# Local attention scores as 64-row, 64-column matmuls, one for each head and block of 64 tokens

## The chip, the cores and the metric

The kernel runs on the eight cores of one Trainium2 chip. Each core computes its own tokens from a window of 384 tokens and nothing passes between cores. The metric is the device time of the slowest core in microseconds (us). TensorE is called PE below (PEld is its weight loads), VectorE DVE, ScalarE ACT, GpSimd POOL and SyncE SP.

## What is computed

Two sequences of 512 tokens x 128 pass a gated wide cross attention, a gated mixture of experts, a gated narrow cross attention and then a gated stack of six local attention layers with gated MLPs. The change touches only the last part, of which this is the core for one layer:

```
def local_attention(q, k, v):            # b, h, n, d; windows of 32 tokens
    ...
    mask = (it < jb) | (it > jb + w) | (jb == -1)
    sim = jnp.einsum('bhwie,bhwje->bhwij', bq, bk2) * QK_SCALE
    sim = jnp.where(mask, -jnp.finfo(sim.dtype).max, sim)
    attn = jax.nn.softmax(sim, -1)
    out = jnp.einsum('bhwij,bhwje->bhwie', attn, bv2)

def attn_layer(x, Wqkv, qs, ksc, Wo):    # 16 heads of 64
    qkv = x @ Wqkv
    ...
    q = l2norm(q) * qs
    k = l2norm(k) * ksc
    ...                                  # rotary factors on q and k
    return out @ Wo

for i in range(DEPTH):                   # 6
    x = attn_layer(shift_tokens(x), ...) + x
    x = ffn_layer(shift_tokens(x), ...) + x
```

Each query sees itself and the 32 keys before it, so a block of 64 queries needs 96 keys.

## The kernel before

`local_stage` works through a list of 14 units (`UNITS`), one for each layer and tile of 128 tokens that is still needed. Thirteen of them are whole, that is they compute attention and the MLP; one (unit 3) computes keys and values only. Nine whole units (1, 2, 4, 5, 6, 7, 9, 11 and 13) attend with both blocks of 64 tokens, and four (0, 8, 10, 12) with the late block alone. Below they are "both-block units" and "late units".

The order on every engine is written out by hand in its function `step(this, next)`: while one unit (`this`) does its softmax, its output projection and its MLP, the next one (`next`) goes through shift, projections of q, k and v in four pieces, rotation, norms and transposes. All engines queue in that fixed order, and semaphores with counts tie them together. PSUM has two banks each for projections (`QK`), scores (`SC`), transposes (`TR`) and the rest (`MX`).

The scores of a unit come in groups of 128 x 384, four in a both-block unit and two in a late unit. Group g lies in `SC[g % 2]`. A group is four matmuls on the whole array. `qT` is laid out block-diagonally with zeros: 128 rows are the two heads of a pair and 128 columns are the 64 tokens of a block for the first head and then for the second. So a group's 128 rows of scores are two heads x 64 tokens, and its four parts of 96 keys are two pairs x two blocks. Ahead of them one bf16 matmul of the identity with `band16` writes the mask. Each group waits for its bank:

```
            if g < 2:
                need(pe, attn_copied, 2 * WHOLES[i] - 1 + g)
            else:
                pe.wait_ge(exp_done, q - 1)
```

Group 2 waits until the exponentials of group 0 have left their bank, group 3 until those of group 1 have.

For each group DVE takes the row maximum (`row_max`, L1453) and multiplies it by the rows' query norm factor (`bias_rows`, L1460); ACT computes four exponentials with that factor as scale and the product as bias (`exp`, L1269, an ACTIVATE and a read of the sum each); DVE inverts the sums (`invert`, L1465); POOL scales the probabilities (`normalise_probs`, L1628); PE transposes them (L1094) and ACT copies them out (L1284). `attend` (L1108) then is 32 matmuls (64 records in the trace) of 96 rows and 64 columns. On ACT the order is exp 0, `shift_x` of the next unit, exp 1, exp 2, `square(next, 0)`, exp 3, `square(next, 1)`; DVE has `row_max(2)` ahead of `invert(0)`, `row_max(3)` ahead of `invert(1)` and `invert(2)`, then `keep_keys` and the rotations (`rotate_cos` L1377, `rotate_sin` L1383) of the next unit.

ACT moves each piece of q into its block-diagonal place with two copies of 64 rows (`copy_head`, L1241), and DVE spreads the query norm factors to rows with four small copies (`place_factors`, L1433). A step ends with the MLP: `gate_rows` (L1144), `up_rows` (L1151), `gelu` (L1311), `hidden` (L1506), `down` (L1159) and `new_x` (L1514).

## Time and profile before

| | |
|---|---|
| Median of three runs | 519.04 us (515.59 to 519.40) |
| Profiled execution, span of its slowest core | 513.1 us |
| Profiled execution, spans of the eight cores | 502.9 to 513.1 us |
| PE busy in the span | 373.7 us, 73% |
| DVE busy | 338.4 us, 66% |
| ACT busy | 301.8 us, 59% |
| POOL busy | 163.4 us, 32% |
| The local stage | from 141 us of the span to its end |

The profiled execution has no time of its own beside its span; the span lies 2.5 us under the fastest of the timed runs and 5.9 us under their median, which takes in what a launch has around the first and last instruction. Busy shares are averages over stages with different limits, and a busy engine need not be the one that is waited for. The steps of the local stage repeat almost exactly, so one of them can be read closely and multiplied.

### The profile page before, as it was taken

How to read it: one execution, taken by the hardware profiler on the slowest of the kernel's cores; microseconds unless marked ns; L12 is line 12 of the kernel's file. 1: busy time of each engine (PE TensorE's matmuls, PEld its weight loads, DVE VectorE, ACT ScalarE, POOL GpSimd, SP SyncE). 2: the span in 40 equal slices, each digit the busy share in tenths (PEclk: the TensorE clock that was granted, in tenths of full speed). 3: DMA queues.
4: the chain of work that ended last, by engine and by line, in shares of the span. 5: the costliest groups of instructions: out<-in, count | busy, mean ns of one | idle time of the engine just before them, and what ended most of it. 6: DMA issues, size and time to landing. Idle time of an engine off the chain costs nothing. (4 is left out here: it accounts for less than half of the span.)

```text
span 513.1 us, 8363 instructions; the slowest of 8 cores (502.9 to 513.1 us)
## 1 busy us (share of the span) xinstructions
PE 373.7 (73%) x2662; PEld 274.6 (54%) x2662; DVE 338.4 (66%) x1040; ACT 301.8 (59%) x801; POOL 163.4 (32%) x194
## 2 busy tenths in 40 slices
PE   1981049779458778775698888888688888887884
PEld 1871025748315566652566665656465656655663
DVE  2470054766466969676669797979788887979513
ACT  1240017125227596963687878787778758884761
POOL 0030030013433526251253535353426342635020
PEclk9986558979878999999789999999999989998765
DMA  5258970000000020500202033202220402010200
GB/s 164 76 142 229 278 241 2 0 1 1 1 1 31 1 63 1 186 1 28 62 2 63 2 74 139 63 3 80 101 63 1 151 31 63 1 33 0 62 1 9
DMA packets 18854, 31.43 MB, mean 61 GB/s; under 512 B 5680, under 2 KB 12987, under 8 KB 18043
## 3 DMA queue, kind: packets, MB, share of 16 engines
q1 hardware_dynamic: 18811, 30.90, 20.2%
q8 instruction: 22, 0.36, 0.3%
q14 instruction: 21, 0.17, 0.1%
HBM read 22.14 MB, written 0.10 MB: 43 GB/s over the span
## 5 line engine op out<-in xcount | busy, mean ns | idle before, releaser
L1614 POOL TENSOR_TENSOR heads<-kept,turned 128x512 f32<-128x512 f32 x54 | 68.5, 1270 | 49.9 <-DVE turned L1383 48.0
L1628 POOL TENSOR_TENSOR probs<-probs,rowinv 128x384 f32<-128x384 f32 x44 | 36.8, 844 | 136.9 <-DVE rowinv L1465 136.9
L1269 ACT ACTIVATE probs<-bank,exp_bias,q_factor 128x96 f32<-128x96 f32 x176 | 73.4, 431 | 3.4 <-DVE exp_bias L1460 2.8
L1038 PE MATMUL bank<-wqkv,xs 128*128 128x512 f32 x108 | 62.7, 668 | 12.1 <-DVE turned L1383 6.0
L1060 PEld LDWEIGHTS bank<-ident,heads 128*128 128x128 f32 x216 | 27.5, 151 | 40.0 <-DVE heads L1441 23.8
L1453 DVE TENSOR_REDUCE neg_max<-bank 128x4 f32<-128x384 f32 x44 | 24.3, 552 | 37.0 <-PE bank L1081 37.0
L1060 PE MATMUL bank<-ident,heads 128*128 128x128 f32 x216 | 34.0, 295 | 19.8 <-DVE heads L1441 19.8
L1081 PEld LDWEIGHTS bank<-kT,qT 128*128 128x128 f32 x352 | 46.8, 198 | 0.5 <-issue 0.3
L1081 PE MATMUL bank<-kT,qT 128*128 128x96 f32 x352 | 46.9, 278 | 0.0
L1260 ACT ACTIVATE squares<-bank 128x512 f32<-128x512 f32 x54 | 32.6, 605 | 23.9 <-PE bank L1038 23.9
L1377 DVE TENSOR_TENSOR kept<-bank,cos_l 128x512 f32<-128x512 f32 x54 | 36.8, 681 | 6.6 <-ACT squares L1260 5.9
L1383 DVE TENSOR_TENSOR turned<-bank,sin_l 128x512 f32<-128x512 f32 x54 | 36.7, 679 | 0.0
L1094 PEld LDWEIGHTS bank<-ident,probs 128*96 128x96 f32 x176 | 19.9, 136 | 29.9 <-POOL probs L1628 20.6
L1269 ACT ACTIVATION_READ_ACCUMULATOR probs<-bank,exp_bias,q_factor 128x1 f32 x176 | 35.7, 203 | 0.0
L1094 PE MATMUL bank<-ident,probs 128*96 128x128 f32 x176 | 28.2, 293 | 9.6 <-POOL probs L1628 7.6
L1044 PE MATMUL bank<-wqkv,xs 128*128 128x512 f32 x56 | 32.9, 676 | 0.0
L1241 ACT COPY qT<-bank 64x512 f32<-64x512 f32 x52 | 30.0, 577 | 1.0 <-PE bank L1060 0.7
L1236 ACT COPY kT<-bank 128x512 f32<-128x512 f32 x28 | 15.2, 588 | 25.0 <-PE bank L1060 25.0
L1278 ACT COPY v_raw<-bank 128x512 f32<-128x512 f32 x28 | 16.4, 587 | 22.3 <-PE bank L1044 22.0
L1038 PEld LDWEIGHTS bank<-wqkv,xs 128*128 128x128 f32 x108 | 17.5, 202 | 21.8 <-DVE turned L1383 11.7
L1118 PEld LDWEIGHTS bank<-wo,aT 128*128 128x128 f32 x208 | 25.1, 192 | 6.9 <-ACT aT L1290 4.9
L1118 PE MATMUL bank<-wo,aT 128*128 128x128 f32 x208 | 25.5, 276 | 1.4 <-ACT aT L1290 1.4
(204 smaller groups left out, 806.9 us busy)
## 6 DMA issues: line engine op xcount, KB each, us to landing
wqkv<-in_L_ffn_Wqkv SPq DMA_DIRECT2D x6, 1536.0 KB, 8.9
v_win<-v_raw SPq DMA_DIRECT2D x13, 384.0 KB, 3.9
v_win<-v_raw SPq DMA_DIRECT2D x9, 256.0 KB, 3.2
w<-in_L_ffn_W SPq DMA_DIRECT2D x6, 341.0 KB, 8.3
v_win<-v_raw SPq DMA_DIRECT2D x9, 128.0 KB, 3.4
w_ew<-in_L_ffn_ew SPq DMA_DIRECT2D x2, 512.0 KB, 4.9
w<-in_L_ffn_W SPq DMA_DIRECT2D x2, 384.0 KB
s_wk<-in_L_xattn_W_K SPq DMA_DIRECT2D x1, 512.0 KB, 8.5
```

The source lines that it names most:

```text
L1038: pe.matmul(QK[p % 2][:], xs[:, 0:P], wqkv[:, layer % 2, first:first + 512], start=True, stop=True).then_inc(qk_out, 1)
L1044: pe.matmul(QK[c][:], xs[:, 0:P], wqkv[:, UNITS[n][0] % 2, first:first + 512], start=True, stop=True).then_inc(v_out, 1)
L1060: ins = pe.transpose(TR[p % 2][:, P * k:P * k + P], heads[:, p, P * k:P * k + P], ident[:])
L1081: ins = pe.matmul(sc[:, KEYS * u:KEYS * u + KEYS], qT[:, pair, block, :], kT[:, pair, HALF * block:HALF * block + KEYS], start=False, stop ...
L1094: ins = pe.transpose(TR[g % 2][0:KEYS, P * u:P * u + P], probs[:, g, KEYS * u:KEYS * u + KEYS], ident[:])
L1118: ins = pe.matmul(MX[1][:, 0:D], aT[:, k, :], wo[:, UNITS[i][0], k, :], start=(k == 0), stop=(k == PAIRS - 1))
L1260: act.activation(squares[:, p, :], QK[p % 2][:], ACT.Square).then_inc(squared, 1)
L1269: ins = act.activation(probs[:, g, KEYS * u:KEYS * u + KEYS], SC[g % 2][:, KEYS * u:KEYS * u + KEYS], ACT.Exp, scale=q_factor[:, pair, blo ...
L1377: dve.tensor_tensor(by_head(kept[:, p, :]), by_head(QK[p % 2][:]), table, ALU.mult)
L1383: dve.tensor_tensor(halves(turned[:, p, :]), halves(QK[p % 2][:])[:, :, ::-1, :], table, ALU.mult)\
L1614: pool.tensor_tensor(heads[:, p, :], kept[:, p, :], turned[:, p, :], ALU.add).then_inc(joined, 1)
L1628: pool.tensor_tensor(p, p, r, ALU.mult).then_inc(probs_done, 1)
```

## The change

All q columns of a piece are now copied to `qT` in one go, without zeros. The scores of one head and one block are one matmul with 64 rows (the head's dimensions) and 64 columns (the block's tokens), so it uses a quarter of the array; two heads and two blocks give the four quarters. The 128 rows of a group in a both-block unit are now the unit's 128 tokens, and its four parts are four heads. A late unit has two heads of 64 tokens in its rows, as before. Since the two heads of a pair lie in different groups, groups are computed in twos: `scores(i, 0)` gives groups 0 and 1, `scores(i, 1)` groups 2 and 3. The second waits for both banks:

```
-            if g < 2:
-                need(pe, attn_copied, 2 * WHOLES[i] - 1 + g)
+            if o == 0:
+                need(pe, attn_copied, 2 * WHOLES[i])
             else:
-                pe.wait_ge(exp_done, q - 1)
...
+                pe.wait_ge(exp_done, GROUPS[i] + 2)
```

```
+        def score(i, g, u, pair, h, block, rows):
+            return pe.matmul(SC[g % 2][rows, KEYS * u:KEYS * u + KEYS],
+                             qT[HD * h:HD * h + HD, pair, HALF * block:HALF * block + HALF],
+                             kT[HD * h:HD * h + HD, pair, HALF * block:HALF * block + KEYS],
+                             start=False, stop=True, skip_group_check=True)
...
+            for g in range(2):
+                pe.matmul(SC[g][:, 0:G], ident16[:], seen, start=True, stop=False, skip_group_check=True)
+            if both:
+                for u in range(4):
+                    for h in range(2):
+                        for block in range(2):
+                            ins = score(i, 2 * o + h, u, 4 * o + u, h, block, slice(HALF * block, HALF * block + HALF))
+                        if u == 3:
+                            ins.then_inc(score_out, 1)
             else:
+                for odd in range(2):
+                    for u in range(4):
+                        for g in range(2):
+                            h = (g + odd) % 2
+                            ins = score(i, g, u, 4 * g + u, h, 1, slice(HALF * h, HALF * h + HALF))
+                            if odd == 1 and u == 3:
+                                ins.then_inc(score_out, 1)
```

The places in the written order, the copies and the factors:

```
         def step(this, next):
             if keys(next):
                 transpose_x(next)
-            if both_blocks(this):
-                scores(this, 2)
             if keys(next):
                 project_qk(next, 0)
             if both_blocks(this):
-                scores(this, 3)
+                scores(this, 1)
...
-            if whole(next):
+            if both_blocks(next):
                 scores(next, 0)
             if whole(this):
                 gate_rows(this)
                 up_rows(this)
-            if whole(next):
-                scores(next, 1)
+            if whole(next) and not both_blocks(next):
+                scores(next, 0)
...
-                for h in range(2):
-                    rows = slice(HD * h, HD * h + HD)
-                    src = TR[p % 2][rows, :].rearrange("p (k b t) -> p k b t", k=4, b=2)
-                    ins = act.copy(qT[rows, pairs, :, HALF * h:HALF * h + HALF], src)
...
+            act.copy(kT[:, pairs, WIN:WIN + P] if c >= 2 else qT[:, pairs, :], src).then_inc(head_copied, 1)
...
+            if whole(next) and not both_blocks(next):
                 place_factors(next)
```

In a both-block unit the rows are tokens, so the scale and bias of the exponentials come straight from `q_nf`, which now has two buffers, and `place_factors` stays for late units alone, with two copies in place of four. The mask is kept in two bf16 forms, `band_rows` and `band_late`, set up by three ACT copies in place of one. `attend` takes the same 32 matmuls in another order. DVE's and ACT's written orders are otherwise the same.

On PE, these rows stand where `this` is a both-block unit and its softmax begins, before the change (unit 9; L1025 is `transpose_x`, L1038 `project_qk`, L1079 the mask, L1081 the scores, L1094 the transposes of the probabilities):

```order
L1025 MATMUL bank<-ident,xn_all 128x128
L1079 MATMUL bank<-band,ident 128x384
L1081 MATMUL bank<-kT,qT 128x96 x4
L1038 MATMUL bank<-wqkv,xs 128x512
L1079 MATMUL bank<-band,ident 128x384
L1081 MATMUL bank<-kT,qT 128x96 x4
L1094 MATMUL bank<-ident,probs 96x128 x4
```

And after it, with L1033, L1046, L1089, L1072 and L1114 for the same five:

```order
L1033 MATMUL bank<-ident,xn_all 128x128
L1046 MATMUL bank<-wqkv,xs 128x512
L1089 MATMUL bank<-band_rows,ident 128x384 x2
L1072 MATMUL bank<-kT,qT 64x96 x16
L1114 MATMUL bank<-ident,probs 96x128 x4
```

The scores of group 2 have moved behind the first projection and stand with those of group 3.

At the end of a step whose next unit is a both-block unit, PE had, before (L1136 is `transpose_normed`, L1144 the gate rows, L1151 the up rows):

```order
L1136 MATMUL bank<-ident,xn 128x128
L1079 MATMUL bank<-band,ident 128x384
L1081 MATMUL bank<-kT,qT 128x96 x4
L1144 MATMUL bank<-xnT,w 128x128 x2
L1144 MATMUL bank<-xnT,w 85x128
L1151 MATMUL bank<-xnT,w 128x128 x2
L1151 MATMUL bank<-xnT,w 85x128
L1079 MATMUL bank<-band,ident 128x384
L1081 MATMUL bank<-kT,qT 128x96 x4
L1159 MATMUL bank<-w,hT 128x128 x3
```

And after (L1157, L1165, L1172 and L1180 are `transpose_normed`, gate, up and down):

```order
L1157 MATMUL bank<-ident,xn 128x128
L1089 MATMUL bank<-band_rows,ident 128x384 x2
L1072 MATMUL bank<-kT,qT 64x96 x16
L1165 MATMUL bank<-xnT,w 128x128 x2
L1165 MATMUL bank<-xnT,w 85x128
L1172 MATMUL bank<-xnT,w 128x128 x2
L1172 MATMUL bank<-xnT,w 85x128
L1180 MATMUL bank<-w,hT 128x128 x3
```

Both groups now stand ahead of the gate rows. Where the next unit is a late one, both stand behind the up rows instead.

## Rows read from the trace of the kernel before

**Rows 1.** Busy time by stretch; columns: length, PE, PEld, DVE, ACT, POOL, clock, DMA

```profile
core 4: us, PE busy (x) PEld busy (x) DVE busy (x) ACT busy (x) POOL busy (x), PEclk, DMA share, GB/s
307.74:333.56 25.82, 21.94 (x186) 16.25 (x186) 21.12 (x66) 21.34 (x62) 11.04 (x13) 1.00 0.30 102
359.37:382.50 23.13, 17.97 (x128) 12.64 (x128) 19.09 (x60) 16.86 (x44) 9.38 (x11) 1.00 0.26 87
```

**Rows 2.** Timeline, 310.4 to 313.8: start, duration, engine, line, operation, idle before

```profile
310.93 0.44 ACT L1269 ACTIVATE probs<-bank,exp_bias,q_factor 128x96 f32<-128x96 f32 x1
...
311.19 0.32 PE L1079 MATMUL bank<-band,ident 128*128 128x384 bf16 x1 [0.55 <-ACT probs L1269]
...
311.35 1.02 PE L1081 MATMUL bank<-kT,qT 128*128 128x96 f32 x8
...
312.21 0.60 PE L1094 MATMUL bank<-ident,probs 128*96 128x128 f32 x4
312.41 0.56 DVE L1453 TENSOR_REDUCE neg_max<-bank 128x4 f32<-128x384 f32 x1 [1.77 <-PE bank L1081]
...
312.56 0.62 ACT L1260 ACTIVATE squares<-bank 128x512 f32<-128x512 f32 x1
...
313.01 0.16 DVE L1460 TENSOR_TENSOR exp_bias<-neg_max,q_factor 128x4 f32<-128x4 f32 x1
...
313.20 0.43 ACT L1269 ACTIVATE probs<-bank,exp_bias,q_factor 128x96 f32<-128x96 f32 x1
...
313.49 0.68 DVE L1377 TENSOR_TENSOR kept<-bank,cos_l 128x512 f32<-128x512 f32 x1
```

**Rows 3.** Busy time of DVE alone, rest of that step

```profile
313.49:333.90 20.41, 19.25 (x57) 1.00 0.15 41
```

**Rows 4.** Timeline of PE around `attend` (L1108)

```profile
316.06 1.10 PE L1094 MATMUL bank<-ident,probs 128*96 128x128 f32 x8
317.08 2.08 PE L1108 MATMUL bank<-pT,v_win 96*64 96x64 f32 x64
319.10 1.12 PE L1038 MATMUL bank<-wqkv,xs 128*128 128x512 f32 x2
```

**Rows 5.** Timeline, end of that step (next unit both-block)

```profile
329.39 0.85 PE L1144 MATMUL bank<-xnT,w 128*128 128x128 f32 x6
...
330.29 0.87 ACT L1311 ACTIVATE gel<-bank,bias 128x128 f32<-128x128 f32 x3 [0.20 <-PE bank L1144]
331.18 1.28 ACT L1269 ACT_TABLE_LOAD   x1
332.47 0.43 ACT L1269 ACTIVATE probs<-bank,exp_bias,q_factor 128x96 f32<-128x96 f32 x1
...
330.66 0.71 DVE L1433 COPY q_factor<-q_nf 64x8 f32<-64x8 f32 x4
```

**Rows 6.** Timeline, end of a step whose next unit is late

```profile
354.39 0.46 ACT L1298 ACTIVATE xnT<-bank,ln_shift,ln_gain 128x128 f32<-128x128 f32 x1 [0.19 <-PE bank L1136]
...
358.30 0.43 ACT L1269 ACTIVATE probs<-bank,exp_bias,q_factor 128x96 f32<-128x96 f32 x1
...
355.22 0.86 PE L1144 MATMUL bank<-xnT,w 128*128 128x128 f32 x6
...
356.58 0.33 PE L1079 MATMUL bank<-band,ident 128*128 128x384 bf16 x1
```

**Rows 7.** Timeline of the last unit, scores of group 3 and what follows

```profile
486.37 0.48 PE L1079 MATMUL bank<-band,ident 128*128 128x384 bf16 x1 [0.25 <-ACT probs L1269]
486.64 1.86 PE L1081 MATMUL bank<-kT,qT 128*128 128x96 f32 x8
...
488.54 0.56 DVE L1453 TENSOR_REDUCE neg_max<-bank 128x4 f32<-128x384 f32 x1 [1.53 <-PE bank L1081]
```

**Rows 8.** Timeline of the first unit (a late one)

```profile
161.03 0.34 PE L1079 MATMUL bank<-band,ident 128*128 128x384 bf16 x1 [0.48 <-ACT qT L1241]
...
161.38 0.43 ACT L1269 ACTIVATE probs<-bank,exp_bias,q_factor 128x96 f32<-128x96 f32 x1 [0.41 <-DVE exp_bias L1460]
```

**Rows 9.** Groups by line: count, busy and mean, idle before

```profile
L1241 ACT COPY qT<-bank 64x512 f32<-64x512 f32 x52 | 30.0, 577 | 1.0 <-PE bank L1060 0.7
```

**Rows 10.** Busy time by stretch, columns as in Rows 1, a stretch at a lower clock

```profile
474.00:478.00 4.00, 4.00 (x10) 2.04 (x9) 3.45 (x17) 1.89 (x4) 0.46 (x1) 0.50 0.00 0
```

88 lines of the change are left out of this document (41 added, 47 removed).

## The prediction

> **What bounds the kernel now.** I read the steps of the local stage first, because the change touches nothing else. A step of a both-block unit takes 25.82 us, and in it PE is busy for 21.94 us, ACT for 21.34 and DVE for 21.12 [rows 1]; no engine is full, so the pace comes from a chain that runs over several of them. A late unit's step takes 23.13 us, 2.69 less. The timeline then shows where the chain runs. After exp 1 there is one place where everything hangs on PE: its mask matmul of group 3 starts at 311.19, the row maximum follows at 312.41, the bias at 313.01, exp 3 at 313.20 [rows 2]. DVE waited 1.77 us for that row maximum and has the rotations of the next unit queued behind it, from 313.49 on. From there DVE is busy for 19.25 of 20.41 us [rows 3]: it sets the pace to the end of the step, and all else in the step follows from when it gets going. What is to be seen in rows 2 is also what ACT does meanwhile. It doesn't wait: exp 2 starts at 310.93, before group 3 has scores at all, and `square(next, 0)` at 312.56. Group 2 was computed during exp 1, since it needed only the bank of group 0.
>
> **Part 1, the new wait (the largest term).** After the change groups 2 and 3 are computed together, after exp 1. What was hidden, the scores, row maximum and bias of group 2, now stands between exp 1 and exp 2. Queued behind it are, on ACT, exp 2, `square(next, 0)`, exp 3 and `square(next, 1)`, and on DVE `invert(0)`, row maximum 3, the inverts (`invert(2)` needs exp 2 itself) and then every rotation of the next unit.
> How long do the 16 small matmuls take? There is no such row; these are the nearest.
> - `attend` has 64 records of 96 rows x 64 columns from 317.08 until the next projection at 319.10, 0.0316 us each [rows 4].
> - The full-array scores take 8 records from 311.35 to 312.21, 0.107 us each [rows 2]. A quarter of that, if four quarters truly run abreast, is 0.027; a half, if only two do, is 0.053.
> - Scaling `attend` from 64 to 96 moving columns gives 0.047. Half of what `attend` takes, 0.016, is the lowest end.
> I take 0.032 for each of 32 records, nearest to `attend`, which already has matmuls of two column halves in turn, and because four quarters give more to overlap against 1.5 times the columns. So 32 x 0.032 = 1.02 us.
> The chain after the change: 0.26 us from 310.93 to the start on PE, as now; two masks, 2 x 0.16 (311.19 to 311.35) = 0.32; 1.02; 0.20 for the last one to finish and DVE to start (312.21 to 312.41); 0.79 from row maximum to exponential (312.41 to 313.20). That is 2.59 us, and exp 2 starts that much later than it did. Then exp 2 with 1.63 us and the square with 0.64, as now, put exp 3 at 2.59 + 2.27 = 4.86 after the point where it used to start at 313.20 - 310.93 = 2.27: again 2.59 later. `square(next, 1)` is 2.59 later, `rotate_cos(next, 0)` 2.3 later, and the second sum of squares, which needs that square, the full 2.59. DVE's gaps after 313.49 are 1.16 us in all, in many pieces, so I credit none. Eight both-block units with a next unit: 8 x 2.59 = 20.7.
> The last unit has no next one, and runs here at a lower clock: masks 0.27 us each, and 32 records I put at 0.056 (half the array's rate ratio to the others), 1.8. Row maximum 2 comes at 486.37 + 0.54 + 1.8 + 0.25 = 488.96 where row maximum 3 came at 488.54 [rows 7], and one exponential group (1.65) more is to come after it: 0.4 + 1.65 = 2.1. Part 1 is 22.8 us; with records of 0.016 it is 18, of 0.053 some 29.
>
> A rule of the Trainium skill speaks to the lowest end: "TensorEngine Tiling (Array Packing)", Performance Considerations, puts about 60 cycles of overhead on each matmul whatever its size, and warns against tiling what is already small. At the full 2.4 GHz that would be 0.025 us as an estimate, so by it the 0.016 end falls away and the sum doesn't go under about +22 us. The same page (Overview, Key Properties) says that a change of tiling mode drains the array. What rows 4 show is that `attend` begins at 317.08, while the full-array transposes before it end at 317.16; a drain is no longer than their normal overlap there, and I add nothing.
>
> **Part 2, the end of the step.** Both groups now stand ahead of the gate rows, so these start later by one more mask and by 1.02 instead of 0.86 us: 0.31. The gelu waits for them already (0.20 us of idle), the table load and exp 0 follow it without a gap [rows 5]. So exp 0 starts 0.31 later and the ring of the next step with it. The eight steps with a both-block next and a whole this: 8 x 0.31 = 2.5.
> For the three late next units the gate rows can start when ACT has its input, 354.39 + 0.46 and little more, at 354.88 instead of 355.22; gate and up take 1.36 as now, so the scores start at 356.24, the row maximum comes 0.32 + 1.02 + 0.20 later, and the exponential at 358.57 instead of 358.30 [rows 6]. That delays `hidden` 1 and 2 and `down`, which stand behind the row maximum on DVE, just as much: 3 x 0.27 = 0.8.
> The first unit, which nothing runs beside, needs both copies of q before any score. They come about 1 us sooner than now, so PE starts near 160.0 instead of 161.03; + 1.54 + 0.79 gives 162.3 for exp 0, now 161.38 [rows 8]: +0.9. In unit 4, after the unit with keys only, exp 0 waits for ACT's own copies, and gains one: -0.6.
>
> **Part 3, what is saved.** ACT loses one of two copies for each of 26 pieces, 26 x 0.58 = 15 us [rows 9]. They lie in the stretch before the gelu, and the gelu waits for PE, not for them: nothing, and if that cover were gone 0.58 a unit. `place_factors` goes from both-block units, 0.71 us each, 6.4 in all [rows 5]. Behind it stands `hidden(this, 0)`, which needs the gelu (its first part ends near 330.65) and the up rows, and both come 0.31 later: what is late next takes it all. PE has 1.02 us for each of 44 groups now and 1.34 for each of 22 twos: 44.9 less 29.5 = 15.4 us, none of it on the chain except in the terms above. The zeroing of `qT` and the mask's copies lie beside DVE's layer norm before the stage, at nothing.
>
> **The sum.** 22.8 + 2.5 + 0.8 + 0.9 - 0.6 = 26.4 us on the profiled span of 513.1. The span stands 5.9 under the median of the runs, and nothing outside it changes, so the same 26 go on 519.04: **545 us**.
>
> **Rivals.**
> 1. The quarters run fully abreast, 0.027 a record, or DVE's gaps of 1.16 us absorb part of the wait. Part 1 is then 8 x 2.43 + 1.9 = 21.3, part 2 8 x 0.15 = 1.2, with +0.3 for the rest: +23, 542. At 0.016 a record it is 535; with the gaps used up, 8 x 1.43 instead of 8 x 2.59, it is 536.
> 2. Only two quarters run at once, or four small matmuls wait for each other's rows: 0.047 to 0.053 a record. Part 1 28 to 29, part 2 8 x 0.8 to 1.0, late units 3 x 0.75: +37 to +41, 556 to 560. For it: 96 moving columns are more than `attend`'s 64. Against: four places instead of two.
> 3. The clock. PE gets two waits more in each both-block step, of 1 to 2 us. The granted clock was 0.50 in one stretch [rows 10], that is 1.2 instead of 2.4 GHz. If it falls once in each of nine units for some 3 us of PE work, up to 1.5 us each, +10 on top: 555. I have it within the range, not in the value, since the step shown kept a clock of 1.00 with PE busy 85% of it.
> 4. On the other side: the busy time of engines sets the pace, not the chain. PE is the busiest of all [rows 1] and loses 15.4 us, ACT loses 15. Should PE's own queue set the end of each step, the time would be 519 - 15 = 504. It decides if PE has no idle of its own in a step. It has 3.9 us, and 0.55 of it directly before the scores in question; and the step can only come out level if there are 2.6 us of slack on ACT after exp 1, where ACT has none until the copies of probabilities. That the change does not do what it says (matmuls that go one after another at 0.107) would be slower still: 32 x 0.075 = 2.4 us more in each of some 20 places, 48 on top.
>
> **How the numbers follow.** Forecast 0.65; rival 1 0.13, rival 2 0.09, rival 3 0.07, rival 4 or something that brings it level 0.06. The range takes in rival 1 whole, the bound of 0.047 a record and most of the clock's: 535 to 558. A measurement here can tell about 1% from no change. Slower by over 1% is 0.94, within 1% 0.03, faster by over 1% 0.03.
>
> **What would show it.** In the profile after: ACT idle for about 2.4 us before exp 2, put down to `exp_bias`, in each both-block unit; a both-block step of 28.6 to 28.8 us between two updates of x, a late one near 23.4 to 23.6; 32 records of the small scores in about 1.2 us; fewer ACT copies without effect; DVE again without gaps once the rotations begin. I am wrong if ACT's wait is short or if the step grows by less than it (slack that I don't see), and wrong in size if the 32 records take 0.9 or 1.7 us.

## The result: 557 us, 8% slower, and the profile after

| | before | after |
|---|---|---|
| Median of the runs made side by side | 519.22 us (515.59 to 522.17) | 557.45 us (556.15 to 559.93) |
| Ratio to before, 95% interval | | 1.0792 [1.0747, 1.0837] |
| Span of the slowest core | 513.1 us (core 4) | 555.7 us (core 5) |
| Mean granted clock of the eight cores | 0.88 to 0.90 | 0.80 to 0.85 |
| PE, DVE, ACT busy | 373.7, 338.4, 301.8 us | 406.8, 336.3, 288.6 us |

All ratios are to the kernel before, run beside it. Some launches of any kernel run slower, with a lower granted clock on the cores of one die or of both, and the ratios leave them out, so a ratio need not be that of the medians, and one run below has none.

The change costs 38 us where 26 were forecast. As a ratio the range ended at 558 / 519.04 = 1.075, and 1.0792 lies just above it. The page of the profile after already says where to look: its groups by line (busy and mean, then the idle time before them and its releaser).

```profile
L1281 ACT ACTIVATE probs<-bank,exp_bias,q_nf 128x96 f32<-128x96 f32 x144 | 60.6, 439 | 29.1 <-DVE exp_bias L1474 28.8
L1129 PE MATMUL bank<-pT,v_win 96*64 96x64 f32 x704 | 40.4, 242 | 0.0
```

ACT now stands idle for 29.1 us ahead of exponentials, 28.8 of it put down to `exp_bias`. That is the new wait. The second row is `attend`, whose 704 records took 24.4 us before and take 40.4 now, though the forecast had no cost for it.

Next come the steps, from one update of x to the next, on the slowest core of each kernel. "Fillers" are matmuls whose result nothing uses; the experiments below add them. B marks a both-block unit, L a late one; unit 3 (keys and values only) is counted with 4.

| unit | 1 B | 2 B | 3+4 B | 5 B | 6 B | 7 B | 8 L | 9 B | 10 L | 11 B | 12 L | 13 B |
|---|---|---|---|---|---|---|---|---|---|---|---|---|
| before | 25.79 | 22.76 | 47.86 | 25.82 | 25.82 | 25.81 | 23.13 | 25.83 | 23.87 | 25.85 | 25.39 | 25.86 |
| after | 29.56 | 29.87 | 49.77 | 29.51 | 29.22 | 30.85 | 22.97 | 30.54 | 24.87 | 30.74 | 25.61 | 32.29 |
| after, fillers (keep_busy) | 28.56 | 26.19 | 48.96 | 28.51 | 28.51 | 29.51 | 24.76 | 30.32 | 24.86 | 30.12 | 24.22 | 25.50 |
| single groups (single_attend) | 28.83 | 23.43 | 48.14 | 25.81 | 26.92 | 27.32 | 23.61 | 25.81 | 24.58 | 25.48 | 23.89 | 25.84 |
| the same, fillers (single_busy2) | 25.84 | 23.43 | 45.86 | 25.81 | 25.81 | 25.81 | 23.14 | 25.81 | 24.57 | 25.55 | 25.44 | 24.55 |

The differences of the first two lines sum to 42.0 us, nearly all of what the span grew by (42.6). A both-block step grew by 3.4 to 5.0 us where 2.9 was forecast; unit 2, whose next unit is the short one, by 7.1, the last unit by 6.4. The last unit differs much from core to core, 27.6 to 32.3 us after the change and 24.6 to 25.9 before. In busy time by stretch, with the columns of [rows 1], two both-block steps, a late one and the last unit are these, and under them three pieces of 4 us of the second step:

```profile
324.84:354.06 29.22, 23.39 (x218) 15.76 (x218) 21.25 (x61) 20.26 (x60) 10.94 (x13) 0.94 0.26 89
354.06:384.91 30.85, 25.29 (x218) 18.06 (x218) 21.51 (x63) 20.97 (x62) 10.95 (x13) 0.83 0.16 51
384.91:407.88 22.97, 17.36 (x144) 11.42 (x144) 18.40 (x56) 15.27 (x40) 9.36 (x11) 1.00 0.22 69
519.64:551.93 32.29, 21.94 (x155) 18.29 (x155) 5.82 (x25) 12.41 (x43) 4.11 (x6) 0.58 0.00 1
...
354.00:358.00 4.00, 1.57 (x5) 0.56 (x5) 0.41 (x2) 3.68 (x17) 0.00 (x0) 0.94 0.00 0
358.00:362.00 4.00, 2.19 (x34) 1.28 (x33) 1.70 (x6) 0.98 (x5) 0.84 (x2) 0.50 0.00 0
362.00:366.00 4.00, 3.96 (x11) 2.55 (x12) 3.27 (x9) 4.00 (x16) 2.73 (x5) 0.50 0.01 2
```

The last column but two is the clock, 1.00 in both steps of [rows 1]. Here it is 0.94, and 0.83 in the longer step. It is at 0.50, that is 1.2 GHz, for the moved scores and what follows them, and ahead of that PE was busy for 1.57 us of 4.00. The timeline of that place, to be laid beside [rows 2]:

```profile
357.91 0.80 PE L1089 MATMUL bank<-band_rows,ident 128*128 128x384 bf16 x2 [0.76 <-ACT probs L1281]
358.63 1.56 PE L1072 MATMUL bank<-kT,qT 64*64 64x96 f32 x32
360.23 0.56 DVE L1464 TENSOR_REDUCE neg_max<-bank 128x4 f32<-128x384 f32 x1 [5.82 <-PE bank L1072]
...
361.02 0.43 ACT L1281 ACTIVATE probs<-bank,exp_bias,q_nf 128x96 f32<-128x96 f32 x1 [3.25 <-DVE exp_bias L1474]
...
362.04 1.09 PE L1114 MATMUL bank<-ident,probs 128*96 128x128 f32 x4 [1.84 <-POOL probs L1643]
```

The chain is the forecast one: masks, 32 records, row maximum, bias, exponential. But exp 2 comes 3.37 us after the point where it could have started (357.65), not 2.59, because masks and scores ran at half clock. And PE, which used to go from the scores of group 3 straight into the transposes, now stands for 1.84 us behind the moved scores.

The end of a step, for [rows 5]: both groups ahead of the gate rows, at a clock of 1.00.

```profile
319.65 0.33 PE L1157 MATMUL bank<-ident,xn 128*128 128x128 f32 x1 [0.37 <-DVE xn L1511]
319.82 0.49 PE L1089 MATMUL bank<-band_rows,ident 128*128 128x384 bf16 x2
320.24 0.89 PE L1072 MATMUL bank<-kT,qT 64*64 64x96 f32 x32
321.06 0.93 PE L1165 MATMUL bank<-xnT,w 128*128 128x128 f32 x6
```

From 320.24 to 321.06, where the gate rows start, it is 0.82 us for 32 records, 0.0256 each. One record lasts 0.249 us on average, in a view of this place by line (mean in ns):

```profile
L1072 PE MATMUL bank<-kT,qT 64*64 64x96 f32 x32 | 0.9, 249 | 0.0
```

So all 32 start within 0.89 - 0.25 = 0.64 us, one every 0.021 us, and the rest of the 0.82 is a longer step from the last of them to the next full-array matmul. With a late next unit, for [rows 6], the same count takes 1.47 us, from 381.44 to 382.91, 0.046 each (0.042 from start to start):

```profile
379.08 0.46 ACT L1310 ACTIVATE xnT<-bank,ln_shift,ln_gain 128x128 f32<-128x128 f32 x1
...
381.02 0.49 PE L1089 MATMUL bank<-band_late,ident 128*128 128x384 bf16 x2
...
381.44 1.54 PE L1072 MATMUL bank<-kT,qT 64*64 64x96 f32 x32
...
382.91 0.49 PE L1180 MATMUL bank<-w,hT 128*128 128x128 f32 x2
383.02 0.56 DVE L1464 TENSOR_REDUCE neg_max<-bank 128x4 f32<-128x384 f32 x1 [1.13 <-PE bank L1072]
```

From the normed rows of ACT (`xnT`, 379.08) to the update of x (384.91) this end takes 5.83 us. In [rows 6] it took 4.98, from 354.39 to 359.37: `down` and the row maximum now stand behind both groups.

`attend`, for [rows 4], at a clock of 1.00: 3.33 us for the same 64 records that took 2.02.

```profile
421.00 3.41 PE L1129 MATMUL bank<-pT,v_win 96*64 96x64 f32 x64
424.33 1.12 PE L1046 MATMUL bank<-wqkv,xs 128*128 128x512 f32 x2
```

And the last unit, for [rows 7]. PE waits 2.98 us ahead of the scores, the clock is at 0.50, and `attend` takes 5.99 us where it took 3.08 (at 493.54) before.

```profile
522.58 0.80 PE L1089 MATMUL bank<-band_rows,ident 128*128 128x384 bf16 x2 [2.98 <-ACT probs L1281]
523.31 1.56 PE L1072 MATMUL bank<-kT,qT 64*64 64x96 f32 x32
...
531.55 5.99 PE L1129 MATMUL bank<-pT,v_win 96*64 96x64 f32 x64
```

### The profile page after: what moved, and what is told of

The parts are those of the page before. It is cut to its first block, busy times and chain, and to the rows that moved or that the text cites. A ratio compares the mean times of both kernels' runs of the same rounds, so it can differ in the third digit from the quotient of the medians.

```text
span 555.7 us, 8968 instructions; the slowest of 8 cores (542.8 to 555.7 us)
## 1 busy us (share of the span) xinstructions
PE 406.8 (73%) x3014; PEld 287.4 (52%) x3014; DVE 336.3 (61%) x996; ACT 288.6 (52%) x777; POOL 160.8 (29%) x193
## 4 chain that ended last, share of the span: by engine, by line
PE 33%; DVE 20%; ACT 12%; issue 9%; POOL 0%; DVEq 0%; ACTq 0%
PE bank L1046 6%; ACT probs L1281 6%; PE bank L1072 5%; PE bank L1129 4%; DVE turned L1395 4%; PE bank L1052 4%; DVE kept L1389 4%; PE bank L1068 3%; PE bank L1114 2%; PE bank L1165 2%; DVE k_nf L1407 2%; PE bank L1139 2%; PE bank L1089 2%; ACT L1281 2%; DVE neg_max L1464 2%
## 5 line engine op out<-in xcount | busy, mean ns | idle before, releaser
L1046 PE MATMUL bank<-wqkv,xs 128*128 128x512 f32 x108 | 77.8, 814 | 26.4 <-ACT xs L1264 20.2
L1281 ACT ACTIVATE probs<-bank,exp_bias,q_nf 128x96 f32<-128x96 f32 x144 | 60.6, 439 | 29.1 <-DVE exp_bias L1474 28.8
L1114 PE MATMUL bank<-ident,probs 128*96 128x128 f32 x176 | 34.6, 341 | 20.4 <-POOL probs L1643 17.6
L1114 PEld LDWEIGHTS bank<-ident,probs 128*96 128x96 f32 x176 | 25.1, 160 | 45.7 <-POOL probs L1643 27.4
L1272 ACT ACTIVATE squares<-bank 128x512 f32<-128x512 f32 x54 | 32.6, 603 | 28.2 <-PE bank L1046 28.2
L1068 PEld LDWEIGHTS bank<-ident,heads 128*128 128x128 f32 x216 | 29.1, 157 | 33.7 <-issue 15.8
L1129 PEld LDWEIGHTS bank<-pT,v_win 96*64 96x64 f32 x704 | 38.5, 153 | 5.0 <-ACT pT L1296 3.7
L1046 PEld LDWEIGHTS bank<-wqkv,xs 128*128 128x128 f32 x108 | 21.5, 246 | 37.7 <-ACT xs L1264 23.2
L1129 PE MATMUL bank<-pT,v_win 96*64 96x64 f32 x704 | 40.4, 242 | 0.0
L1052 PE MATMUL bank<-wqkv,xs 128*128 128x512 f32 x56 | 35.7, 727 | 0.0
L1281 ACT ACTIVATION_READ_ACCUMULATOR probs<-bank,exp_bias,q_nf 128x1 f32 x144 | 30.6, 212 | 0.0
L1139 PE MATMUL bank<-wo,aT 128*128 128x128 f32 x208 | 27.2, 287 | 1.4 <-ACT aT L1302 1.4
L1072 PEld LDWEIGHTS bank<-kT,qT 64*64 64x64 f32 x704 | 22.6, 165 | 9.7 <-issue 9.7
L1072 PE MATMUL bank<-kT,qT 64*64 64x96 f32 x704 | 27.5, 293 | 0.0
```

What stands on the lines that cost most here:

```text
L1046: pe.matmul(QK[p % 2][:], xs[:, 0:P], wqkv[:, layer % 2, first:first + 512], start=True, stop=True).then_inc(qk_out, 1)
L1052: pe.matmul(QK[c][:], xs[:, 0:P], wqkv[:, UNITS[n][0] % 2, first:first + 512], start=True, stop=True).then_inc(v_out, 1)
L1068: ins = pe.transpose(TR[p % 2][:, P * k:P * k + P], heads[:, p, P * k:P * k + P], ident[:])
L1072: return pe.matmul(SC[g % 2][rows, KEYS * u:KEYS * u + KEYS], qT[HD * h:HD * h + HD, pair, HALF * block:HALF * block + HALF], kT[HD * h:HD ...
L1114: ins = pe.transpose(TR[g % 2][0:KEYS, P * u:P * u + P], probs[:, g, KEYS * u:KEYS * u + KEYS], ident[:])
L1129: ins = pe.matmul(SC[o][HD * h:HD * h + HD, col:col + HALF], v_win[:, block, first:first + HD], pT[:, g, P * u + HALF * k:P * u + HALF * k ...
```

## The experiments

Three suspects came out of this: the new wait, the small matmuls with the way they are ordered (scores and `attend`), and the clock.

### The wait alone, attention's order alone, the wait undone, and the clock

**wait_only** is the kernel before with its full-array scores; only the two groups go together after exp 1.

```
-                pe.wait_ge(exp_done, q - 1)
+                pe.wait_ge(exp_done, GROUPS[i] + 2)
...
-            if both_blocks(this):
-                scores(this, 2)
             if keys(next):
                 project_qk(next, 0)
             if both_blocks(this):
+                scores(this, 2)
                 scores(this, 3)
```

> The kernel before with one edit: groups 2 and 3 of a both-block unit are computed one after the other, both after exp 1, as the change does, but with the old full-array matmuls, the old layout and the old order of attend. Theory 1 (the wait is most of the loss): 0.26 + 2 x 1.02 + 0.20 + 0.79 = 3.3 us from exp 1 to exp 2 in each of nine units, less 0.9 in the last; so +25 to +29 us over the kernel before, 545 to 549, and some more (up to 555) where the longer gap lets PE's clock fall. Rival (the loss is mainly in the small matmuls themselves and in the new order of attend): under +15, below 534.

Measured: 547.47 us, 1.0601 [1.0527, 1.0674]. The total is the expected one, but not its working. In the steps that kept a clock of 1.00 exp 2 comes 2.27 us later and not 3.3, since row maximum 2 needs group 2 alone; such steps take 28.15 to 28.55 us. This is one of them (columns as above) with the wait in it:

```profile
394.66:422.81 28.15, 22.33 (x186) 16.34 (x186) 21.75 (x65) 21.36 (x62) 10.95 (x13) 1.00 0.14 46
```

```profile
400.12 0.43 ACT L1268 ACTIVATE probs<-bank,exp_bias,q_factor 128x96 f32<-128x96 f32 x1 [2.16 <-DVE exp_bias L1459]
```

Most other both-block steps with a whole next unit are below 1.00 and take 29.0 to 30.5 us. So the wait brings the lower clock with it when the scores fill the array, too, and the 6.0% are the wait and what it costs in clock.

**attend_order** is the changed kernel with the two heads of `attend` in turn again, so that consecutive matmuls write different halves of the bank's rows.

```
-            for g in half_groups(i, o):
-                for u in range(4):
-                    for k in range(2):
+            for u in range(4):
+                for k in range(2):
+                    for g in half_groups(i, o):
```

> The changed kernel with one edit: attend takes the two heads of a pair in turn, so that consecutive matmuls write different 64-row halves of PSUM, as in the kernel before; the changed kernel keeps one half for eight matmuls. Theory (the order costs): 64 records fall from 3.34 us to about 2.1 us at full clock. If PE's attend is on the chain in every both-block step, 9 x 1.3 = 12 us and more at half clock: 544 to 547 against 557.5. If it is on the chain only where DVE is not the limit (units 2 and 13): 5 to 6 us, 551 to 553. Rival: the order doesn't matter, attend stays at 3.3 us and the time at 557.

Measured: 553.58 us, 1.0691 [1.0601, 1.0781], against 1.0792 [1.0747, 1.0837] with the changed order. The both-block steps are as long as after the change (29.5, 29.3 and 30.5 us for units 5 to 7): where a next unit keeps DVE busy, the order of `attend` is hidden. The last unit is 27.23 us, 5.06 less. There the low clock is back at 1.00 before `attend` ends, which takes 3.34 us, while in the changed kernel it stays at 0.50 through `attend` (5.99 us) and most of the output projection. The intervals overlap, so the total of 4 us isn't shown by the times. Nor are the 5 us all the order's: on the eight cores of attend_order this unit takes 27.2 to 27.7 us, in the changed kernel 27.55 to 32.3, the longest where the clock stayed low.

**single_groups** is the changed kernel with one group at a time, at the old places and with the old waits. A group of a both-block unit then is one head of each pair with its two blocks, two quarters of the array in turn.

```
-        def scores(i, o):
+        def scores(i, g):
...
+                pe.wait_ge(exp_done, GROUPS[i] + g - 1)
...
+            for u in range(4):
+                for k in range(2):
+                    ins = score(i, g, u, 4 * (g // 2) + u, g % 2, k, slice(HALF * k, HALF * k + HALF))
```

> The changed kernel with the scores in single groups again, at the old places and with the old waits (group 2 after exp 0, group 3 after exp 1); small matmuls, layout, single copies and the new order of attend stay. Each group has only two quarters in turn, about 0.046 us a record, 0.73 us a group against 0.86 before. Theory 1 (the wait): both-block steps fall from about 30 us to 26 to 27, the whole to 520 to 530, what is left over 519 being attend (5 to 12 us). Rival (the small matmuls keep PE too idle or drain it at each change of tiling): stays over 540.

Measured: 526.03 us, 1.0163 [1.0097, 1.0229]. With wait_only this fixes the largest cause from both sides: the wait without small matmuls costs 6.0%, with the lower clock that it brings, and the small matmuls without the wait 1.6%.

**keep_busy** is the changed kernel with fillers (the identity with a mask, into a free bank): five behind the transpose of x, four behind the first projection and nine behind the moved scores, in both-block steps.

```
+            if both_blocks(this):
+                keep_busy(next, 5)
             if keys(next):
                 project_qk(next, 0)
             if both_blocks(this):
+                keep_busy(next, 4)
                 scores(this, 1)
+                keep_busy(next, 9)
```

> The changed kernel with extra bf16 mask matmuls (128 x 384) in PE's gaps of each both-block step, written to a projection bank that is free: 5 before the first projection, 4 before the scores of groups 2 and 3, 9 behind them. They add no wait. Clock theory: the gaps around the moved scores let the granted clock fall to half, which costs 0.85 us between exp 1 and exp 2 and more in the transposes and attend behind. With the gaps filled the clock stays at 1.00 there, exp 2 starts 2.5 to 2.6 us after exp 1, and the time falls by 8 to 15 us, to 543 to 550. Rival: the clock costs nothing on the chain; same time within 3 us, or slower by what the extra matmuls hold up (each at half clock 0.32 us).

Measured: 546.95 us, 1.0544 [1.0468, 1.0621]; the cores' mean clock was 0.892 to 0.905 where the changed kernel had 0.80 to 0.85. More work on PE, 10 us less time. Two steps of it, units 5 and 7 (columns as above), and the place of the new wait in the first:

```profile
293.34:321.85 28.51, 24.96 (x236) 16.77 (x236) 21.27 (x62) 20.22 (x60) 10.95 (x13) 1.00 0.18 37
350.36:379.87 29.51, 25.61 (x236) 17.43 (x236) 21.69 (x63) 20.69 (x62) 10.96 (x13) 1.00 0.17 56
```

```profile
297.17 0.48 PE L1089 MATMUL bank<-band_rows,ident 128*128 128x384 bf16 x2
297.58 0.89 PE L1072 MATMUL bank<-kT,qT 64*64 64x96 f32 x32
298.41 1.64 PE L1110 MATMUL bank<-band_rows,ident 128*128 128x384 bf16 x9
```

```profile
299.30 0.43 ACT L1292 ACTIVATE probs<-bank,exp_bias,q_nf 128x96 f32<-128x96 f32 x1 [2.27 <-DVE exp_bias L1485]
```

This is the step that the forecast had drawn, at a clock of 1.00: 0.26 us to the start on PE, masks 0.41, the 32 records 0.83, DVE 0.10 later (298.51), and 0.79 to the exponential: 2.39 us against 2.59. The whole step is 28.51 us, 2.69 more than before; 0.30 are left for its end. Units 1, 5 and 6 take 28.5 us at 1.00 on all eight cores. Unit 7, whose next unit is a late one, takes 29.51 at 1.00 too, 3.70 more than before. That is so on two cores; on the other six its clock is 0.94 and it takes 30.25 to 30.27.

### Can the new wait be filled?

If the wait is the cost, other work might be moved into it. **fill_gap** is attend_order with `square(next, 0)` ahead of exp 2 and `square(next, 1)` ahead of exp 3 on ACT, the first rotation ahead of row maximum 2 on DVE, and the first sum of squares and `keep_keys` behind row maximum 3.

```
         def step(this, next):
+            if whole(this):
+                invert(this, 0)
+                invert(this, 1)
+            if keys(next):
+                rotate_cos(next, 0)
+                rotate_sin(next, 0)
             if both_blocks(this):
+                row_max(this, 2)
                 bias_rows(this, 2)
...
                 row_max(this, 3)
                 bias_rows(this, 3)
...
+            if keys(next):
+                sum_squares(next, 0)
+                keep_keys(next)
```

> The changed kernel with attend's heads in turn, and with groups 2 and 3 still computed together after exp 1, but work of the next unit put into the wait by the written order: ACT does its first square ahead of exp 2 and its second ahead of exp 3, DVE inverts groups 0 and 1 and rotates piece 0 ahead of row maximum 2. Theory 1 says that what is lost is what is queued behind the wait: DVE's rotations then start 1.9 us sooner, and what stays late are exp 3 and the probabilities behind it by 2.5 us, of which 0.6 to 1.5 us a step reach the end. 522 to 532, against 553.6 with the old order. Rival (the probabilities of groups 2 and 3 are themselves the chain, whatever DVE does): 545 or more.

Measured: 558.54 us, 1.0736 [1.0509, 1.0964]. A new wait had taken the place of the old one. This row of DVE says which: the fourth invert stood ahead of the second sum of squares and waited for exp 3.

```profile
313.29 0.18 DVE L1479 RECIPROCAL rowinv<-rowsum 128x4 f32<-128x4 f32 x1 [1.96 <-ACT probs L1281]
```

**fill_gap2** moves that invert behind the second rotation.

> fill_gap with one repair: DVE's inversion of group 3, which waited 1.96 us for exp 3 with the sums of squares and the second rotation queued behind it, stands behind that rotation now. Theory 1 (what is lost is the work queued behind the wait): steps of 29.0 us fall to 26.5 to 27.5, the whole to 528 to 540. Rival (exp 3 and the probabilities of groups 2 and 3, late by 2.5 us and more, are the chain by themselves): 29 us steps again, over 548.

Measured: 546.17 us, 1.0542 [1.0445, 1.0638], 1.4% under attend_order's 1.0691 [1.0601, 1.0781], with intervals that still touch. The steps say more: units 5 and 6 take 27.8 to 28.5 us, though at a clock of 0.88, where attend_order has 29.1 to 29.5. So in them part of the wait was filled; about 2 us over the 25.82 of before were not.

**early_rotate** asks the same of the kernel before: square 0 ahead of exp 2 and the first rotation ahead of row maximum 3, where DVE waited 1.77 us [rows 2]. On POOL the rotary tables (`tables(next)`) move ahead of the first probabilities.

```
 # ACT
-            if both_blocks(this):
-                exp(this, 2)
             if keys(next):
                 square(next, 0)
             if both_blocks(this):
+                exp(this, 2)
                 exp(this, 3)
 # DVE, ahead of row_max(this, 3)
+            if keys(next):
+                rotate_cos(next, 0)
+                rotate_sin(next, 0)
 # POOL, behind join(this, 3)
-                normalise_probs(this, 0)
             if keys(next):
                 tables(next)
             if whole(this):
+                normalise_probs(this, 0)
```

> The kernel before (block-diagonal q, full-array scores) with another order around the same place: ACT does the next unit's first square ahead of exp 2, DVE its first rotation ahead of row maximum 3, and POOL the rotary tables ahead of the first probabilities. DVE waits 1.77 us there now and then is busy to the end of the step. If what is queued behind that wait sets the pace, as theory 1 says, a both-block step falls from 25.82 us by about 1 us, the whole by 8 to 11 us, to 0.98 of the kernel before. Rival (the probabilities are the chain): same or slower, since exp 2 and 3 come 0.4 to 0.6 us later.

Measured: 528.40 us, 1.0217 [1.0146, 1.0288]. **single_early** is the same reorder in single_attend (below), which had 1.0205.

> The same reorder in single_attend (small matmuls in single groups). By theory 1 it gains the same 8 to 11 us on single_attend's 1.02 of the kernel before, so 1.00 +- 0.01; if the low clock eats it, 1.02.

Measured: 531.68 us, 1.0273 [1.0194, 1.0351]. The first got slower although DVE lost a wait; the second can't be told from its parent. The trace of early_rotate shows two reasons, here in a step of 27.43 us; most others take 26.9 to 27.0:

```profile
319.82 0.43 ACT L1269 ACTIVATE probs<-bank,exp_bias,q_factor 128x96 f32<-128x96 f32 x1 [0.35 <-DVE exp_bias L1459]
...
321.48 0.60 ACT L1260 ACTIVATE squares<-bank 128x512 f32<-128x512 f32 x1
322.83 1.13 DVE L1397 TENSOR_SCALAR k_nf<-k_nf 128x16 f32<-128x16 f32 x1
```

and the last of these in the kernel before:

```profile
316.21 0.18 DVE L1398 TENSOR_SCALAR k_nf<-k_nf 128x16 f32<-128x16 f32 x1
```

Square 1 starts 7.94 us after the update of x (313.54), and 7.11 us in the kernel before (314.85 against 307.74); the second sum of squares waits for it. In other steps of this run it starts 7.49 us behind the update, and they are shorter by about as much (26.99 us). But 7.49 is only 0.38 more than before, and these steps are still 1.1 us longer than before. The rest is on DVE: a small operation that took 0.18 us takes 1.13 beside POOL's `heads`, others take 0.38 for 0.16 to 0.22 beside the tables that the edit moved. So DVE's wait could not simply be filled, and the queue of ACT, four exponentials and two squares in a row, passes a delay on. That this queue alone is the chain of a step isn't shown.

### What is left without the wait

**single_attend** is single_groups with the heads of `attend` in turn, that is small matmuls without any of the change's new waits or orders.

> Single groups at the old places (as in single_groups) and attend's heads in turn (as in attend_order), both in the changed kernel. What is left of the change: small matmuls for the scores, one copy of q in place of two, fewer factor copies. Theory (the wait and attend's order are all that the change lost): attend's 1.3 us a both-block step come back, so 526 falls by 6 to 9 us, to 517 to 520, within 1% of the kernel before. Rival (the small matmuls or the low clock still cost): stays at 523 to 526.

Measured: 528.50 us, 1.0205 [1.0085, 1.0324]. Steps that nothing disturbed took 25.81 us, the length of before, and others 27 to 29 (the table above). Busy time by stretch, an undisturbed step and then 2 us pieces of a disturbed one:

```profile
291.80:317.61 25.81, 22.25 (x218) 15.25 (x218) 20.46 (x62) 20.14 (x60) 11.04 (x13) 1.00 0.14 34
...
346.00:348.00 2.00, 2.00 (x19) 0.99 (x18) 0.81 (x3) 1.96 (x9) 0.09 (x1) 0.83 0.00 0
348.00:350.00 2.00, 2.00 (x18) 1.34 (x17) 0.00 (x0) 2.00 (x11) 1.56 (x3) 0.50 0.04 12
```

The clock halves just behind the first small scores of the step, which have idle of 0.44 and 0.54 us ahead of them on PE:

```profile
344.94 0.33 PE L1033 MATMUL bank<-ident,xn_all 128*128 128x128 f32 x1 [0.44 <-DVE xn_all L1519]
345.80 0.32 PE L1086 MATMUL bank<-band_rows,ident 128*128 128x384 bf16 x1 [0.54 <-ACT probs L1272]
```

The kernel before has the first of these gaps, but 0.10 us in place of the second:

```profile
308.14 0.33 PE L1025 MATMUL bank<-ident,xn_all 128*128 128x128 f32 x1 [0.45 <-DVE xn_all L1514]
308.57 0.32 PE L1079 MATMUL bank<-band,ident 128*128 128x384 bf16 x1
```

If the clock is the cause, filling those gaps should give the time back. **single_busy** puts three fillers behind the first projection only.

> single_attend with 3 extra bf16 mask matmuls ahead of the scores of group 3 (of the first transposes in late units), where PE waits for ACT. An undisturbed step of single_attend takes 25.81 us as before the change, but some take 27 to 29 at a lower clock. Clock theory: with the fillers the steps are all near 25.8, the mean granted clock rises from 0.86 to 0.90, and the time to that of the kernel before, within 1%. Rival (what single_attend loses is not the clock): stays 1.5 to 2% above the kernel before.

Measured: 527.63 us, 1.0232 [1.0144, 1.0319]: no gain. The steps of units 5 and 6 are at 27.4 us and a clock of 0.94 on nearly every core. The place was wrong, or the cause. **single_busy2** puts three more at the start of the step, ahead of the first small scores, and both in late units too; **before_busy** is its control, the same six in the kernel before.

```
             if keys(next):
                 transpose_x(next)
+            if whole(this):
+                keep_busy(next, 3)
             if both_blocks(this):
                 scores(this, 2)
             if keys(next):
                 project_qk(next, 0)
             if both_blocks(this):
+                keep_busy(next, 3)
                 scores(this, 3)
+            elif whole(this):
+                keep_busy(next, 3)
```

> The kernel with single groups of small matmuls at the old places and attention's heads in turn, and in each whole unit six idle mask matmuls more: three behind the transpose of x, where PE has 0.53 us idle, and three behind the first projection. Without them this kernel took 1.0205 of the time before, with steps of 25.81 us where nothing slowed them and 26.9 to 28.8 where the granted clock was low at the first small scores. Theory A, the clock: what is left of the loss is a lower clock that the small matmuls and the gaps around them bring. Then filled gaps give most steps 25.8 us and the kernel 518 to 522 us. Theory B, the small matmuls themselves: the steps stay at 26.5 to 27.5 with the clock of the stretch at 1.00 too, 526 to 530 us. Theory C: the fillers cost as much as they give, since each holds PE for 0.24 us ahead of scores that ACT waits for: 530 us or more.

> The kernel before with the same six idle mask matmuls in each whole unit, as the control of the run beside it: what the fillers cost or give where the scores use the whole array. If the fillers are free, the time stays within 1% of 519 us and the steps at 25.82; if they lie on the chain, up to 3 x 0.24 us a step, 9 to 10 us in all, 528 us. If the kernel before also loses to a low clock in some steps, and the fillers hold it up, it becomes faster than before, down to 512 us.

Measured: single_busy2 **512.86 us, 0.9939 [0.9910, 0.9969]**; before_busy 516.28 us, 0.9965 [0.9927, 1.0004]. The first is theory A: six fillers a unit take 2.7 points off (0.9939 against 1.0205), the cores' mean clocks go from between 0.833 and 0.869 to between 0.890 and 0.914, and on all eight cores the steps of units 1, 5, 6, 7 and 9 are at 1.00 and take 25.81 to 25.89 us. It is the one kernel here whose interval lies below 1, by 0.6%. The control says that full-array scores gain little or nothing from the same fillers: nearly all their both-block steps had kept 1.00 without them. So the 2.7 points are what single_attend had lost to the clock. Whether the shorter scores or the longer gap of 0.54 us ahead of them let it fall isn't settled, as the fillers mend both. Between the two kernels with fillers, 512.86 and 516.28, the small matmuls bring under 1%.

```profile
283.51:309.32 25.81, 23.10 (x224) 15.75 (x224) 20.45 (x61) 20.14 (x60) 11.05 (x13) 1.00 0.16 42
```

```profile
309.90 0.65 PE L1099 MATMUL bank<-band_rows,ident 128*128 128x384 bf16 x3
310.59 0.32 PE L1086 MATMUL bank<-band_rows,ident 128*128 128x384 bf16 x1
310.85 0.88 PE L1072 MATMUL bank<-kT,qT 64*64 64x96 f32 x16
311.65 1.13 PE L1046 MATMUL bank<-wqkv,xs 128*128 128x512 f32 x2
312.62 0.65 PE L1099 MATMUL bank<-band_rows,ident 128*128 128x384 bf16 x3
```

L1099 is the fillers. DVE and ACT are busy for 0.7 and 1.2 us less in that step than in [rows 1], and the step is as long as before: what the change saves isn't on the chain.

**groups_busy** is single_busy2 with the changed order of `attend` put back, one head's eight matmuls and then the other's.

> The kernel with single groups at the old places and six idle mask matmuls in each whole unit, which took 0.9939 of the time before, with one part of the change put back: attention in the changed order, in which eight matmuls in a row write the same half of a bank. If that order is hidden behind DVE in both-block steps and costs in the last unit alone (64 records at 0.052 instead of 0.032 us), it is 1.5 to 3 us more, 514.5 to 516 us. If it brings the low clock by itself or is on the chain, 1.3 us in each of nine units, 525 us.

Measured: 520.35 us, 0.99 [0.9693, 1.0107]. The interval is too wide for a price, but the traces give one: 64 records in 3.4 us, and steps of 25.79 to 25.84 us in units 5, 6, 7 and 9 on all cores, so there the order costs nothing. Unit 2, whose next unit is the short one, takes 23.96 to 23.99 us on the six cores at 1.00, where single_busy2 has 23.43 to 23.48. The last unit takes 25.0 us at a clock of 0.86 on seven cores; single_busy2 has 22.9 to 23.2 at 0.85 on five. So with the clock held up the order costs 0.5 us in the one and about 2 in the other.

### The wait with the clock held up

**attend_busy** is keep_busy with the two heads of `attend` in turn.

> attend_order and keep_busy together in the changed kernel. Clock 0.9 again. If the two costs are apart, 557 less 10 (clock) less 4 to 5 (attend): 541 to 544. If filling the gaps already took what attend's order cost (a slow attend hurt because the clock was low): 546 as in keep_busy. What is then left over 517 is the wait at full clock: 9 x 2.5 and the ends of the steps.

Measured: 550.79 us (541.57 to 552.18), without a ratio. Its last unit takes 24.7 to 24.8 us at a clock of 0.86, unit 2 takes 25.7 at 1.00 on six cores. **wait_busy** is attend_busy that has fillers in late units too (5, 5 and 8 in both-block steps), and was to leave the forecast's own sum.

> The changed kernel with attention's heads in turn and idle mask matmuls in every whole unit, late units too: five behind the transpose of x, then five (three in a late unit) behind the first projection, and eight behind the moved scores of a both-block unit. It keeps the new wait and takes the low clock and attention's order away, so it should leave what the forecast had summed. If the forecast's terms hold at a clock of 1.00, both-block steps are 28.5 us and the kernel takes 8 x 2.69 + 2.1 + 0.8 us more than before, less what the fillers give by themselves: 538 to 542 us. If the wait costs more than that by itself, or the fillers can't hold the clock beside it, 546 us or more, as with fillers in both-block units alone.

Measured: 549.79 us, 1.0585 [1.0452, 1.0718]. It did not come to the 538 to 542 us. Its step of 28.53 us is that of keep_busy, at a clock of 1.00, but other steps fall below it:

```profile
187.75:216.28 28.53, 23.59 (x238) 15.44 (x237) 21.25 (x61) 20.26 (x60) 10.94 (x13) 1.00 0.16 43
321.06:351.70 30.64, 26.72 (x236) 16.77 (x236) 21.27 (x61) 20.29 (x60) 10.95 (x13) 0.89 0.26 87
341.00:343.00 2.00, 1.64 (x9) 0.99 (x8) 1.96 (x7) 0.82 (x2) 1.92 (x4) 0.85 0.00 0
343.00:345.00 2.00, 2.00 (x7) 1.36 (x6) 1.72 (x9) 0.63 (x2) 1.06 (x1) 0.50 0.01 4
```

The fillers held the clock where they stood, and it fell elsewhere, at 342, in the heads' transposes and the projections of v near the step's end. With the wait in the step, PE has idle in more than one place (0.94 and 0.36 us shortly ahead of 342), and filling one doesn't settle the rest. Even at a clock of 1.00, on core 4, units 7, 9 and 11, whose next unit is late, take 29.54, 29.52 and 29.18 us and not 28.5.

## Why the prediction was wrong in size

**Right: the mechanism and its sign.** The new wait is most of the loss (wait_only 1.0601, single_groups 1.0163), and in units 1, 5 and 6 at a clock of 1.00 it came to 2.69 us where Parts 1 and 2 had 2.59 + 0.31. The records took less than assumed, the masks more.

**Part 1, the duration of the small matmuls.** I took 0.032 us a record from `attend`; four quarters in turn take 0.0256 up to the next matmul, near rival 1's 0.027. That is 0.2 us a step to the good. The masks took 0.41, not 0.32: the second mask is followed by the first small record after 0.26 us (310.59 to 310.85 in single_busy2), where a full-array record followed after 0.16 (311.19 to 311.35, [rows 2]).

**The step that failed: rival 3, the clock, left out of the value.** The prediction had "+10 on top" for it and put it "within the range, not in the value, since the step shown kept a clock of 1.00". That a step without the wait keeps the clock says nothing about one with it. Seven both-block steps can be compared with the same step at a clock of 1.00, from keep_busy and, for units 9 and 11, wait_busy:

| unit | 1 | 2 | 5 | 6 | 7 | 9 | 11 | sum |
|---|---|---|---|---|---|---|---|---|
| grew by, changed kernel | 3.77 | 7.11 | 3.69 | 3.40 | 5.04 | 4.71 | 4.89 | 32.6 |
| grew by, clock 1.00 | 2.77 | 3.43 | 2.69 | 2.69 | 3.70 | 3.69 | 3.33 | 22.3 |
| forecast | 2.90 | 2.59 | 2.90 | 2.90 | 2.86 | 2.86 | 2.86 | 19.9 |

So of the 42.0 us by which the steps grew, 10.3 in these seven go with the lower clock. Of the rest, 1.9 is in unit 3+4, whose clock is below 1.00 in both kernels, 1.1 in the late units and 6.4 in the last. That the 10.3 are the clock's rests on steps of one kernel that differ in the clock (unit 7 of keep_busy, 29.51 and 30.26) and on keep_busy, which took 10 us off by fillers alone. But neither attend_busy nor wait_busy came to the sum without the clock, so how low the cost of the wait could be made stays open. So does what lets the clock fall in one step and not in the next, equal one.

**The second fault: Part 3, "`attend` takes the same 32 matmuls in another order".** This was costed at nothing, without a row. It made 64 records 3.33 us long instead of 2.02. In most both-block steps DVE covers it. It costs 0.5 us in unit 2 and, at equal clocks near 0.85, about 2 in the last unit (groups_busy). The wait itself costs the last unit about what was forecast, 2.1: attend_busy has 24.7 to 24.8 us at 0.86, before_busy 22.8 to 23.0 at 0.85 on three cores. The remainder of the 6.4 us is a low clock that lasted longer: 0.58 in the mean, and 0.67 before.

**The third: Part 2, a late unit ahead.** The small scores of a late unit were put at 0.27 us in the step before it, with records of 0.032. They took 0.046, since they use two quarters of the array only, which the change's own list of matmuls told, and which I had not read off it. From `xnT` to the update of x this end grew by 0.85 us (4.98 to 5.83), and units 7, 9 and 11 at a clock of 1.00 by 3.3 to 3.7 where 2.86 was forecast, 2.1 more in all. Ahead of a both-block unit the end cost the 0.30 that the wait leaves over, as forecast (0.31). The late units' own steps were put at 23.4 to 23.6 us; they took 22.97 at 1.00, and 24.87 and 25.61 at a lower clock (before 23.13, 23.87 and 25.39).

**Part 3, the rest.** ACT lost 13.2 us of work (15 forecast) and gained nothing by it; rival 4 fell. Rival 2's total (556 to 560) was near the measured one, but not its reason: its 0.047 to 0.053 a record was met by two quarters, not four.

The Trainium skill, "TensorE: Matmul & The Clock Gate", "Loop structure matters more than you think", shows a loop whose matmuls run cold because each waits long for a DMA, and one in which they follow without such a wait. The runs here agree in kind only: the waits were for ACT and DVE and under 1 us, and single_busy2, which closed them, gained 2.7 points. The skill's "TensorEngine Tiling (Array Packing)", Performance Considerations, led me to a floor of 0.025 us a record. That was a misreading, and the 0.0256 is no support for it: the page speaks of matmuls, a matmul here is two records, and records started 0.021 us apart, under the floor. The same page's Overview speaks of four independent tiles of 64 x 64: the trace has 0.107 us a full-array record [rows 2] and 0.0256, 4.2 times the rate. For the drain at a change of tiling mode, which the prediction takes from its Key Properties and puts at nothing, the 0.10 us more between mask and first small record is the one sign here; a weight load that isn't hidden would look the same.

## What to carry to other kernels

Before costing a merged wait, list what is queued behind it on the engine it stops, and price it twice: at the clock of the step as it was, and at half clock for TensorE's part of the chain, since a longer wait opens gaps in front of and behind those very matmuls. Compare steps of equal clock before you split a loss into causes; a sum over a launch mixes them. When small matmuls replace large ones, write down which quarter of the array each one uses in issue order; the rate follows from how many different ones take turns, and this holds for the matmuls that were only reordered, too. If granted clocks drop after a change, put a few fillers in the gaps, with the same in the old kernel as control, before blaming the arithmetic.

## What the runs showed of the hardware

At a clock of 1.00 the rate of small records goes by how many different quarters take turns. Up to the next matmul, four quarters in turn take 0.0256 us each (32 in 0.82), two quarters that share their rows 0.0506 (16 in 0.81, single_groups), and two on the diagonal, with neither rows nor output half in common, 0.046 (32 in 1.47). Part of this is a fixed piece at the end. From start to start it is 0.021 for four quarters (0.64 us for the 32) and 0.042 for two, whichever two: 1.54 us less 0.25 for the 32 of a late unit, 0.88 less 0.25 for the 16 of a single group. Times the number of quarters this is 0.083 to 0.085, less than the 0.107 of a full-array record. `attend`, whose matmuls fill 96 rows and one column half, shows the same by halves: 0.0316 when the halves take turns, 0.052 when one half gets eight in a row.

The granted clock fell and came back within single steps, several times in a launch. In single_attend it fell at the small scores of a step's start, behind gaps of 0.44 and 0.54 us on PE; with fillers in these gaps the both-block steps kept 1.00. The kernel with full-array scores, which has 0.10 us in place of the 0.54, kept 1.00 in nearly all of these steps without them and gained only 0.35% from the same fillers, less than its interval. I had not expected that PE work which computes nothing could make a kernel 2.7 points faster.

Small DVE operations stretched beside POOL: one of 128x16 took 0.18 us in the kernel before and 1.13 in early_rotate, where it ran beside a POOL operation of 1.27 us.
